# Graph attention, linear attention and experts in one kernel: projection pieces dealt to the sort's steps, the keys' sum as a Gram column, squared keys scaled on ScalarE

## The chip, the cores and the metric

The kernel is one program on one core of a Trainium2 chip. The metric is the device time of one launch in microseconds (us), the median of several runs. Engines are named as in the profile: PE (TensorE matmuls), PEld (its weight loads), DVE (VectorE), ACT (ScalarE), POOL (GpSimd) and SP (SyncE, which issues most DMAs).

## The reference

x holds 6,250 nodes of 256 values; there are 106,250 edges. Three blocks are added up:

```
xn = layernorm(x)
# gnn: h = xn W^T + b; per edge leaky_relu(a1[row] + a2[col]); softmax over each row's edges; sum of att * h[col]
# mix: q, k, v = split(xn W_qkv + b_qkv); q -= mean(q); k -= mean(k)
#      k2 = k*k / (sum(k*k) + 1e-7)          # per node
#      k2 = k2 / max(norm over the nodes, 1e-12)   # per channel
#      q2 = likewise, normed per node
#      out = (v + q2 (k2^T v) / sqrt(N)) W_out + b_out
x = x + gnn + mix
x = x + ffn(layernorm(x))                    # 8 experts, the best two of each node
```

What matters here is the mix block's key side. Since v is linear in xn, k2^T v is worked out from the Gram product k2^T xn (256 x 256) and from the sum of k2 over the nodes, which carries v's bias; the norm over the nodes needs the sum of k2 squared.

## The kernel before

The first stage does two independent things at once. **The sort**: all edges are sorted by destination bucket as a bitonic network on a 128 x 896 tile. `first_vector` runs it on DVE. The first 28 exchanges (k = 1 to 7, the loop with `done`) stay within a partition's row; the text calls this the lane stage. Then k = 8 to 17 follow: for each k the tile is turned by seven 128 x 128 transposes on PE (`turn_all`, L523) after DVE has signalled `to_rows` (L1013), lifted out of PSUM by ACT and DVE (`lift`, L871 and L872), put through k - 8 exchanges (`exchange`, L864 and L865: a min and a max), turned back after `to_cols` (L982), lifted, and put through six more. That makes 20 turns in ten rounds; one more turn after the last round brings the sorted keys back (L1013 again). An exchange needs the one ahead of it; `negate` (L860) flips signs between rounds. Meanwhile ACT counts the rows of each bucket by 48 Sign passes over the 128 x 896 tile (`bucket`, L581), whose result DVE needs before the first turn (L918).

**The projections**: 49 tiles of 128 nodes go through layer norm, transposition and the products with W. Their work is cut into 252 numbered pieces ("slots"): slot s does step lag of tile i where s = 5 i + lag. So five slots make one tile's worth of work on each engine. PE: lag 1 transposes xn (L470, L471), lag 3 the q and k product (L498, L500), lag 4 the h product (L507), lag 5 the v product (L514, L516), lag 7 transposes q2 (L490, L491), lag 11 the Gram product (L477) with the keys' sum (L480: two products with a column of ones) and the squares' sum (L483). ACT: lag 0 xn (L599), lag 2 xn transposed (L625), lag 4 k squared (L606), lag 5 q squared (L613), lag 6 its square (L619), lag 8 q2 transposed (L631), lag 9 kn squared (L637). DVE: lag 5 h (L766), lag 6 base (L772), lag 7 the key's reciprocal sum (L776, L778), lag 8 kn = k2 times that (L788), and the statistics of a later tile (L704, L706).

Every engine runs its slots in order, in places fixed by hand: one per exchange of the last LANE = 10 lane exchanges, GAP = 6 after each turn's signal, and one per exchange after a lift. ACT does EARLY = 2 of a GAP's slots before it lifts. Before the first slot DVE prepares the weights (`fold`, L720 to L755, now after 18 lane exchanges); PE's first slot waits for it (`wcat_ready`). ACT does buckets 1 to 10, the first `deviations` (L588), buckets 11 to 26, then a slot and two buckets at a time.

After the sort `tables_tensor` and `mix_tensor` run on PE (L1087, L1090, L1042), `mix_vector` copies the Gram product out of PSUM (L1050), a barrier of PE, DVE and ACT follows (L198), and then come the gather stage (878 indirect DMAs by POOL, L1135), routing and experts, which the change does not touch.

Of the kernel before, what the change touches and what calls it, by code (L numbers as in the profile page):

```python
# [16 lines left out]
ALU = mybir.AluOpType  # L17
# [42 lines left out]
def build(nc, x, src, dst, w_h, w_hT, b_h, w_a, b_a, w_qkv, w_vT, b_qkv, w_out, b_out, b_cols, w_router, w13, w2, out):  # L60
    assert (E + NBK * 127) // P <= USED <= GT <= SW and 0 < REST <= G and ROWS6 < PAD0 and (2 * N + NE * 127) // P <= MT
    ctx = ExitStack()
    with ctx:
# [139 lines left out]
        xn = [take(2, C) for _ in range(4)]  # L203
# [116 lines left out]
        gram_ps, ksum_ps = psum[2], psum[3][:, 0:4]  # L320
# [8 lines left out]
        LANE, GAP, EARLY = 10, 6, 2  # L329
# [83 lines left out]
        def first_pool(pool):  # L413
# [15 lines left out]
            pool.memset(bias_parts[:, :], 0.0)  # L429
            pool.memset(eps[:, :], EPS)  # L430
# [10 lines left out]
        def first_tensor(pe):  # L441
# [3 lines left out]
            def fold():  # L445
# [15 lines left out]
                mm(gram_ps, ident[:, :], zeros[:, 0:512], start=True, stop=False, skip_group_check=True)  # L461
                mm(ksum_ps, ident[:, :], zeros[:, 0:4], start=True, stop=False, skip_group_check=True)

            def piece(s):
# [73 lines left out]
            for k in range(8, 18):  # L538
# [6 lines left out]
                slots(GAP + k - 7)  # L545
                pe.wait_ge(S("to_cols"), k - 7)
                turn_all(cols_ps, turn_r[(k - 8) % 2], "cols_turned")
                slots(GAP + 7)
# [26 lines left out]
        def first_scalar(act):  # L575
# [14 lines left out]
            def piece(s):  # L590
# [4 lines left out]
                if i is not None:  # L595
# [3 lines left out]
                    a(xn[i % 4][:, :], x_in[i % XR][:, :], ACT.Identity, scale=rstd[:, i:i + 1], bias=shift_x[:, i:i + 1])\  # L599
                        .then_inc(S("xn_ready"), 1)  # L600
                i = tile_at(s, 4)
                if i is not None:
                    act.wait_ge(S("qk_done"), i + 1)
                    if i > 1:
                        act.wait_ge(S("kn_ready"), i - 1)
                    a(k2[i % 2][:, :], qk_ps[:, C:2 * C], ACT.Square, accum_out=k2s[:, i:i + 1]).then_inc(S("k2_ready"), 1)  # L606
# [20 lines left out]
                if i is not None:  # L627
# [14 lines left out]
            for b in range(1, 11):  # L642
                bucket(b)
            act.wait_ge(S("pool_filled"), 1)
            deviations(0)
            for b in range(11, 27):
                bucket(b)
            for j in range(LANE):
                slots(1)
                bucket(27 + 2 * j)  # L650
                bucket(28 + 2 * j)
            for b in range(27 + 2 * LANE, NBK):
                bucket(b)
            act.wait_ge(S("hist_ready"), NBK - 1)
            for k in range(8, 18):
# [22 lines left out]
                slots(GAP - EARLY + k - 7)  # L678
# [6 lines left out]
                slots(GAP - EARLY + 7)  # L685
# [11 lines left out]
        def first_vector(dve, o):  # L697
# [59 lines left out]
            def piece(s):  # L757
# [24 lines left out]
                i = tile_at(s, 8)  # L782
                if i is not None:
                    dve.wait_ge(S("k_steps"), k_steps(i + 1))
                    if i > 1:
                        dve.wait_ge(S("gram_done"), i - 1)
                        dve.wait_ge(S("kn2_ready"), i - 1)
                    v.tensor_scalar(kn[i % 2][:, :], k2[i % 2][:, :], rk[:, i:i + 1], None, ALU.mult).then_inc(S("kn_ready"), 1)  # L788
# [109 lines left out]
            for k in range(1, 8):  # L898
                for j in range(k - 1, -1, -1):
# [5 lines left out]
                    if done == 15:  # L905
                        norms(0)
                    if done == 28 - LANE:
# [39 lines left out]
            for k in range(8, 18):  # L947
# [12 lines left out]
                if D <= P:  # L960
                    w = SW if D < P else 6 * P
                    lift(to[:, 0:w], rows_ps[:, 0:w], *parts(D), 1)
                elif D == 2 * P:
                    lift(to, rows_ps, lambda x: x[:, 512:640], lambda x: x[:, 768:896], 0)
                    lift(to, rows_ps, lambda x: x[:, 0:256], lambda x: x[:, 256:512], 1)
# [951 lines left out]
```

## Time and profile before

| | us |
|---|---|
| median of 3 runs | 2784.69 (2780.03 to 2786.13) |
| the profiled execution | 2785.58 |
| its span on the core | 2783.9 |
| start to the first turn | 77.39 |
| first turn to the last turn back | 316.7 |
| last turn back to the turn after the sort | 14.65 |
| rest of the span | 2375.1 |

The span is cut where PE starts turns (L523): these are the points at which the sort passes from DVE to PE. The projections must keep within the same stretches, so each stretch is as long as the later of the two needs. The busy shares of a stretch tell which engine has little left to give; the idle time listed for an engine tells what it waited for.

### The profile page before, as it was taken

How to read it: one execution, taken by the hardware profiler on the slowest of the kernel's cores; microseconds unless marked ns; L12 is line 12 of the kernel's file. 1: busy time of each engine (PE TensorE's matmuls, PEld its weight loads, DVE VectorE, ACT ScalarE, POOL GpSimd, SP SyncE). 2: the span in 40 equal slices, each digit the busy share in tenths (PEclk: the TensorE clock that was granted, in tenths of full speed). 3: DMA queues.
4: the chain of work that ended last, by engine and by line, in shares of the span. 5: the costliest groups of instructions: out<-in, count | busy, mean ns of one | idle time of the engine just before them, and what ended most of it. 6: DMA issues, size and time to landing. Idle time of an engine off the chain costs nothing.

```text
span 2783.9 us, 47456 instructions
## 1 busy us (share of the span) xinstructions
PE 2298.1 (83%) x12677; PEld 1887.0 (68%) x12677; DVE 1806.7 (65%) x6112; ACT 1255.5 (45%) x3763; POOL 1131.0 (41%) x1153
## 2 busy tenths in 40 slices
PE   2899994888788877787887788642999999999998
PEld 1667663566566655565665566432899999999997
DVE  8667774777777777777777777653555555555553
ACT  7444435555555555555555555442222222222222
POOL 0000006666666666666666664156122222222222
PEclk7999996877766888878787767555999999999999
DMA  2233323333344343343443336455122222222222
GB/s 73 88 109 105 97 74 103 106 103 106 105 107 109 106 106 107 106 107 107 109 106 106 99 100 70 147 182 180 31 36 35 35 35 36 35 35 36 35 36 28
DMA packets 141253, 239.21 MB, mean 86 GB/s; under 512 B 27089, under 2 KB 100562, under 8 KB 140230
## 3 DMA queue, kind: packets, MB, share of 16 engines
q0 software_dynamic: 62352, 142.72, 23.0%
q1 hardware_dynamic: 78646, 93.50, 10.9%
q8 instruction: 110, 1.80, 0.3%
q14 instruction: 145, 1.19, 0.1%
HBM read 175.97 MB, written 60.15 MB: 85 GB/s over the span
## 4 chain that ended last, share of the span: by engine, by line
PE 53%; DVE 16%; issue 14%; another core or an unknown queue 8%; DVEq 4%; ACT 2%; POOL 2%; DMA 1%; SPq 0%; POOLq 0%; ACTq 0%
PE psum L1680 18%; PE psum L1173 11%; PE psum L1713 10%; DVEq L1291 3%; DVE arena L1272 3%; PE psum L1164 2%; PE psum L500 2%; DVE arena L864 2%; DVE arena L865 2%; PE psum L1181 2%; DVE arena L1283 1%; DVE arena L1316 1%; PE psum L507 1%; POOL arena L1135 1%
## 5 line engine op out<-in xcount | busy, mean ns | idle before, releaser
L1135 POOL DMA_INDIRECT arena<-table,arena x878 | 850.0, 968 | 472.7 <-issue 234.1
L1173 PE MATMUL psum<-arena 128*128 128x257 f32 x1756 | 692.6, 525 | 242.9 <-DVE arena L1272 172.6
L1173 PEld LDWEIGHTS psum<-arena 128*128 128x128 f32 x1756 | 373.3, 246 | 457.0 <-issue 376.4
L1272 DVE SCALAR_TENSOR_TENSOR arena<-arena,psum 128x257 f32 x878 | 421.4, 480 | 333.5 <-remote 213.4
L1680 PE MATMUL psum<-arena 128*128 128x128 f32 x4620 | 551.5, 275 | 0.6 <-ACT arena L1735 0.6
L1680 PEld LDWEIGHTS psum<-arena 128*128 128x128 f32 x4620 | 541.9, 192 | 6.7 <-issue 0.9
L1817 POOL DMA_INDIRECT out<-arena x105 | 163.1, 1554 | 665.9 <-ACT arena L1742 616.3
L1200 ACT ACTIVATE arena<-arena 128x128 f32<-128x128 bf16 x880 | 281.1, 391 | 129.6 <-DVE arena L1286 60.3
L1713 PE MATMUL psum<-arena 128*128 x1260 | 290.5, 379 | 0.8 <-ACT arena L1742 0.8
L1213 ACT ACTIVATE arena<-arena 128x128 f32<-128x128 bf16 x880 | 281.2, 391 | 7.1
L1164 PEld LDWEIGHTS psum<-arena 128*128 128x128 f32 x1760 | 253.1, 218 | 24.2 <-issue 20.3
L1164 PE MATMUL psum<-arena 128*128 128x2 f32 x1760 | 238.8, 258 | 19.8 <-ACT arena L1221 19.3
L1713 PEld LDWEIGHTS psum<-arena 128*128 128x128 f32 x1260 | 230.4, 190 | 30.2 <-issue 1.2
L1208 ACT ACTIVATE arena<-arena 128x4 f32<-128x4 f32 x220 | 45.2, 205 | 427.7 <-DVE arena L1255 337.0
L1742 ACT ACTIVATE arena<-psum,arena 128x256 f32<-128x256 f32 x105 | 50.0, 476 | 370.6 <-PE psum L1713 370.6
L1776 DVE COPY arena<-arena 128x2560 f32 x105 | 157.1, 1496 | 77.3 <-issue 57.8
L1786 DVE TENSOR_TENSOR arena<-psum,arena 128x512 f32<-128x512 f32 x105 | 72.7, 693 | 179.4 <-ACT arena L1749 179.4
L1181 PEld LDWEIGHTS psum<-arena 128*128 128x128 f32 x880 | 143.0, 175 | 56.0 <-issue 32.0
L1181 PE MATMUL psum<-arena 128*128 128x128 f32 x880 | 169.0, 325 | 14.3 <-ACT arena L1200 13.9
L439 POOL COPY arena<-arena 128x2 f32<-128x2 f32 x49 | 16.7, 341 | 377.5 <-DVE arena L766 377.5
L1308 DVE TENSOR_REDUCE arena<-psum 128x4 f32<-128x512 f32 x220 | 150.3, 683 | 17.0 <-remote 9.5
L1286 DVE TENSOR_TENSOR arena<-arena 128x512 bf16<-128x512 bf16 x220 | 151.8, 690 | 0.5 <-issue 0.5
(333 smaller groups left out, 3045.5 us busy)
## 6 DMA issues: line engine op xcount, KB each, us to landing
mix_inputs<-arena SPq DMA_DIRECT2D x147, 128.0 KB
arena<-table,arena POOLq DMA_INDIRECT x878
arena<-expert_in SPq DMA_DIRECT2D x105, 129.0 KB
arena<-mix_inputs SPq DMA_DIRECT2D x49, 256.0 KB
arena<-in_w SPq DMA_DIRECT2D x6, 1364.0 KB
out<-arena SPq DMA_DIRECT2D x50, 128.0 KB
table<-arena SPq DMA_DIRECT2D x49, 129.0 KB
arena<-in_x SPq DMA_DIRECT2D x49, 128.0 KB
```

What stands on the lines that cost most here:

```text
L1135: pool.indirect_dma_start(rows_in[j][:, q * TW:(q + 1) * TW], None, table_d[:, :], bass.IndirectOffsetOnAxis(ap=col_all[:, t:t + 1], axis=0))\
L1164: last = mm(psum[2 + b][:, 2 * q:2 * q + 2], member[b][:, q * P:(q + 1) * P], lb[b][:, q:q + G + 2:G + 1], start=True, stop=True)
L1173: mm(psum[4 + q][:, 0:C + 1], weight[b][:, q * P:(q + 1) * P], rows_in[g][:, q * TW:q * TW + C + 1], start=True, stop=True).then_inc(S("pr ...
L1181: last = nc.tensor.transpose(psum[b][:, q * P:(q + 1) * P], masked[b][:, q * P:(q + 1) * P], ident[:, :])
L1200: a(masked[j % 2][:, q * P:(q + 1) * P], hot[j][:, q * P:(q + 1) * P], ACT.Copy, scale=a2s[j % 2][:, q:q + 1]).then_inc(S("masked_ready"), 1)
L1213: a(weight[b][:, q * P:(q + 1) * P], hot[(j - 3) % RING][:, q * P:(q + 1) * P], ACT.Copy, scale=wexp[b][:, q:q + 1]).then_inc(S("weight_re ...
L1272: v.scalar_tensor_tensor(here, here, alpha[(j - 5) % RING][:, q:q + 1], psum[4 + q][:, 0:C + 1], ALU.mult, ALU.add).then_inc(S("acc_done"), 1)
L1286: v.tensor_tensor(hot[j].rearrange("p (q r) -> p q r", q=G), iota_b.unsqueeze(1).to_broadcast([P, G, P]), lane_row[:, ds(i * G, G)].unsque ...
L1680: last = mm(to, weights(c), xst[i % 2][:, c * P:(c + 1) * P], start=(c == 0), stop=(c == 1))
L1713: last = mm(psum[6][:, 0:C], gg[i % 2][:, c * P:(c + 1) * P], w2_sb[:, bass.ds(e * (FC * C) + c * C, C)], start=(c == 0), stop=(c == FC - 1))
L1776: v.tensor_copy(to[:, :, 0:10 * P].rearrange("p k (m n) -> p k m n", m=2), of[:, :, :, FL:F])
L1817: pool.indirect_dma_start(out[:, :], bass.IndirectOffsetOnAxis(ap=slot_row[b][:, 0:1], axis=0), yo[b][:, :], None, compute_op=ALU.add).the ...
```

## The change

It does four things.

1. The slots are put in other places. LANE is 18, GAP is 3, and the exchanges after a lift get 1, 2, 1, 2, ... slots (`dealt`). ACT does 16 buckets ahead of `deviations`, then goes to the slots at once and deals the other 32 buckets over the 18 lane slots. `fold` comes after 10 lane exchanges.
2. The Gram product is formed the other way round: kn is the stationary operand, xn the moving one. xn's tiles get a 257th column of ones, so the 257th column of the product is the keys' sum, and the two one-column products of L480 go.
3. kn is made by ACT (Copy with a per-partition scale, lag 8) in place of DVE, and kn squared is made by ACT from k2 with the same scale, in place of from kn.
4. After the sort the Gram product, now transposed, is turned back by four PE transposes and copied once more, ahead of L1042.

```diff
-        xn = [take(2, C) for _ in range(4)]
+        xn = [take(2, C + 1) for _ in range(4)]
...
-        LANE, GAP, EARLY = 10, 6, 2
+        LANE, GAP, EARLY, BUCKETS = 18, 3, 2, 16
+
+        def dealt(step):
+
+            return 1 + step % 2
+
+        def phase_slots(steps):
+            return GAP + sum(dealt(e) for e in range(steps))
...
+            for j in range(4):
+                pool.memset(xn[j][:, C:C + 1], 1.0)
...
                     for c in range(2):
-                        mm(gram_ps[:, c * C:(c + 1) * C], xn[i % 4][:, c * P:(c + 1) * P], kn[i % 2][:, :],
+                        mm(gram_ps[c], kn[i % 2][:, c * P:(c + 1) * P], xn[i % 4][:, :],
                            start=False, stop=False, skip_group_check=True)
                     for c in range(2):
-                        mm(ksum_ps[:, c:c + 1], kn[i % 2][:, c * P:(c + 1) * P], ones[:, 0:1],
-                           start=False, stop=False, skip_group_check=True)
-                    for c in range(2):
-                        last = mm(ksum_ps[:, 2 + c:3 + c], kn2[i % 2][:, c * P:(c + 1) * P], ones[:, 0:1],
+                        last = mm(ksq_ps[:, c:c + 1], kn2[i % 2][:, c * P:(c + 1) * P], ones[:, 0:1],
...
+                i = tile_at(s, 8)
+                if i is not None:
+                    act.wait_ge(S("k_steps"), k_steps(i + 1))
+                    if i > 1:
+                        act.wait_ge(S("gram_done"), i - 1)
+                    a(kn[i % 2][:, :], k2[i % 2][:, :], ACT.Copy, scale=rk[:, i:i + 1]).then_inc(S("kn_ready"), 1)
                 i = tile_at(s, 9)
                 if i is not None:
-                    act.wait_ge(S("kn_ready"), i + 1)
                     if i > 1:
                         act.wait_ge(S("gram_done"), i - 1)
-                    a(kn2[i % 2][:, :], kn[i % 2][:, :], ACT.Square).then_inc(S("kn2_ready"), 1)
+                    a(kn2[i % 2][:, :], k2[i % 2][:, :], ACT.Square, scale=rk[:, i:i + 1]).then_inc(S("kn2_ready"), 1)
...
-                v.tensor_scalar(kn[i % 2][:, :], k2[i % 2][:, :], rk[:, i:i + 1], None, ALU.mult).then_inc(S("kn_ready"), 1)
...
-                    if done == 15:
+                    if done == 28 - LANE:
                         norms(0)
-                    if done == 28 - LANE:
                         fold()
...
             pe.wait_ge(S("gt_copied"), 1)
+            for cx in range(2):
+                for ck in range(2):
+                    last = nc.tensor.transpose(psum[2][:, cx * C + ck * P:cx * C + ck * P + P],
+                                               gt_sb[:, ck * C + cx * P:ck * C + cx * P + P], ident[:, :])
+            last.then_inc(S("gt_turned"), 1)
+            pe.wait_ge(S("gt_copied"), 2)
```

What this moves on the engines shows at three places. First DVE at the 10th lane exchange, where the tenth's max is followed by the next exchange before:

```order
L864 TENSOR_TENSOR arena<-arena 128x448
L865 TENSOR_TENSOR arena<-arena 128x448
L860 TENSOR_SCALAR arena<-arena 128x14x32
L864 TENSOR_TENSOR arena<-arena 128x28x16
L865 TENSOR_TENSOR arena<-arena 128x28x16
```

Now `norms(0)` (L721, L723) and `fold` (from L730) stand there, and the sort goes on after them:

```order
L867 TENSOR_TENSOR arena<-arena 128x448
L868 TENSOR_TENSOR arena<-arena 128x448
L721 RECIPROCAL arena<-arena 128x5
L723 SCALAR_TENSOR_TENSOR arena<-arena 128x5
L730 TENSOR_SCALAR arena<-arena 128x49
L732 TENSOR_REDUCE arena<-arena 128x2 x2
```

Second ACT from its first deviations (L588 before) to the copy of the first transposed tile (L625 before); the 128x896 rows are buckets:

```order
L581 ACTIVATE arena<-arena 128x896 x10
L588 ACT_TABLE_LOAD
L588 ACTIVATE arena<-arena 128x5
L581 ACTIVATE arena<-arena 128x896 x16
L599 ACTIVATE arena<-arena 128x256
L581 ACTIVATE arena<-arena 128x896 x4
L625 ACTIVATE arena<-psum 128x256
```

The same stretch now, with L606 for the first xn tile and L633 for the copy: 20 buckets stood between the deviations and the copy, now three do.

```order
L588 ACTIVATE arena<-arena 128x896 x16
L595 ACT_TABLE_LOAD
L595 ACTIVATE arena<-arena 128x5
L606 ACTIVATE arena<-arena 128x256
L588 ACTIVATE arena<-arena 128x896 x3
L633 ACTIVATE arena<-psum 128x256
```

Third PE, which before had its first nine slots between the first turn (19 rows) and the second; its last seven rows up to the second turn are these, with the Gram product as L477, L480 and L483:

```order
L516 MATMUL psum<-arena 128x256 x2
L470 MATMUL psum<-arena 128x128
L471 MATMUL psum<-arena 128x128
L477 MATMUL psum<-arena 128x256 x2
L480 MATMUL psum<-arena 128x1 x2
L483 MATMUL psum<-arena 128x1 x2
L523 MATMUL psum<-arena 128x128 x7
```

Now the whole way from the first turn to the second (L530 both) has four slots in it, and the Gram product is L487 and L490:

```order
L530 MATMUL psum<-arena 128x128 x7
L505 MATMUL psum<-arena 128x512
L507 MATMUL psum<-arena 128x512 x2
L514 MATMUL psum<-arena 128x259 x2
L521 MATMUL psum<-arena 128x256
L523 MATMUL psum<-arena 128x256 x2
L480 MATMUL psum<-arena 128x128
L481 MATMUL psum<-arena 128x128
L487 MATMUL psum<-arena 128x257 x2
L490 MATMUL psum<-arena 128x1 x2
L530 MATMUL psum<-arena 128x128 x7
```

## Rows read from the trace of the kernel before

**Rows 1.** Stretches: busy time of each engine, granted PE clock, DMA share, GB/s.
```profile
0.00:77.39 77.39, 20.66 (x61) 12.70 (x62) 62.81 (x158) 57.41 (x118) 4.16 (x24) 0.74 0.21 66
77.39:394.12 316.73, 300.83 (x1537) 225.28 (x1537) 220.53 (x603) 141.29 (x508) 16.02 (x47) 0.98 0.32 101
```
**Rows 2.** Waits of PE, 77 to 411 us: us in total, times, longest.
```profile
PE psum L523 <- DVEq L1013: 11.5, 9, 1.6
```
**Rows 3.** Timeline of PE, one tile at full clock: start, us, line.
```profile
306.20 0.27 PE L470 MATMUL psum<-arena 128*128 128x128 f32 x1
...
307.28 0.50 PE L480 MATMUL psum<-arena 128*128 128x1 f32 x4
307.64 0.58 PE L483 MATMUL psum<-arena 128*128 128x1 f32 x4
...
308.56 1.88 PE L500 MATMUL psum<-arena 128*128 128x512 f32 x4
...
312.12 0.27 PE L470 MATMUL psum<-arena 128*128 128x128 f32 x1
...
317.92 0.99 PE L523 MATMUL psum<-arena 128*128 128x128 f32 x7 [0.68 <-DVEq L982]
318.74 0.27 PE L514 MATMUL psum<-arena 128*128 128x256 bf16 x1
```
**Rows 4.** Timeline of ACT in the lane stage.
```profile
27.31 1.28 ACT L588 ACT_TABLE_LOAD   x1 [9.27 <-DVE arena L706]
...
28.81 1.03 ACT L581 ACTIVATE arena<-arena 128x896 bf16<-128x896 f32 x1
...
45.22 0.58 ACT L599 ACTIVATE arena<-arena 128x256 f32<-128x256 f32 x1
...
50.72 0.38 ACT L625 ACTIVATE arena<-psum 128x256 f32<-128x256 f32 x1 [0.82 <-PE psum L471]
...
72.23 0.20 ACT L581 ACTIVATION_READ_ACCUMULATOR arena<-arena 128x1 f32 x1
```
**Rows 5.** Timeline of DVE in the lane stage.
```profile
29.15 0.62 DVE L865 TENSOR_TENSOR arena<-arena 128x448 f32<-128x448 f32 x1
...
40.54 0.19 DVE L720 TENSOR_SCALAR arena<-arena 128x49 f32<-128x49 int32 x1
...
72.56 0.21 DVE L918 TENSOR_TENSOR arena<-arena 128x49 f32<-128x49 f32 x1 [8.13 <-ACT arena L581]
```
**Rows 6.** Timeline of PE, its first slot.
```profile
50.00 0.47 PE L470 MATMUL psum<-arena 128*128 128x128 f32 x1 [25.59 <-DVE arena L755]
```
**Rows 7.** Groups by line, 0 to 430 us: busy us, mean ns, idle before.
```profile
L599 ACT ACTIVATE arena<-arena 128x256 f32<-128x256 f32 x49 | 29.0, 592 | 0.0
...
L637 ACT ACTIVATE arena<-arena 128x256 f32<-128x256 f32 x49 | 20.0, 408 | 0.0
```
**Rows 8.** Timeline of DVE, an exchange and the kn slot behind it.
```profile
307.93 0.60 DVE L864 TENSOR_TENSOR arena<-arena 128x448 f32<-128x448 f32 x1
...
308.98 0.35 DVE L788 TENSOR_SCALAR arena<-arena 128x256 f32<-128x256 f32 x1
```
**Rows 9.** Timeline of PE around 165 us.
```profile
165.49 1.76 PE L523 MATMUL psum<-arena 128*128 128x128 f32 x7 [1.47 <-DVEq L1013]
...
167.46 3.62 PE L500 MATMUL psum<-arena 128*128 128x512 f32 x4
```
**Rows 10.** The stretch after that stall, columns as in rows 1.
```profile
165.00:171.00 6.00, 5.51 (x13) 3.30 (x14) 1.24 (x4) 0.00 (x0) 0.00 (x0) 0.50 0.14 44
```
**Rows 11.** Timeline of ACT, the xn of a tile.
```profile
305.23 0.59 ACT L599 ACTIVATE arena<-arena 128x256 f32<-128x256 f32 x1
```
**Rows 12.** Timeline of DVE, first lift after the last turn back.
```profile
399.88 0.62 DVE L871 TENSOR_TENSOR arena<-psum,arena 128x448 f32<-128x448 f32 x1
```
**Rows 13.** Timeline after the sort.
```profile
412.92 0.68 DVE L1050 COPY arena<-psum 128x512 f32<-128x512 f32 x1
...
413.65 3.51 PE L1042 MATMUL psum<-arena 128*128 128x256 f32 x8
```

More of the change, by code:

```diff
@@ L319, in build @@
         edge_ps = psum_all[0:NT, SW + NT + 1:SW + NT + 3]
[L320 removed]
+        gram_ps, ksq_ps = [psum[2][:, 0:C + 1], psum[3][:, 0:C + 1]], psum[3][:, C + 1:C + 3]
+        gram_all = psum_all.rearrange("p (b c) -> p b c", c=512)[:, 2:4, :]
         def halves(ap, d, h):
@@ L460, in fold @@
                 last.then_inc(S("folded"), 1)
-                mm(gram_ps, ident[:, :], zeros[:, 0:512], start=True, stop=False, skip_group_check=True)
-                mm(ksum_ps, ident[:, :], zeros[:, 0:4], start=True, stop=False, skip_group_check=True)
+                for c in range(2):
+                    mm(psum[2 + c][:, 0:C + 3], ident[:, :], zeros[:, 0:C + 3], start=True, stop=False, skip_group_check=True)
             def piece(s):
@@ L544, in first_tensor @@
                 turn_all(rows_ps, turn_t[first_turn if k == 8 else 0], "rows_turned")
-                slots(GAP + k - 7)
+                slots(phase_slots(k - 7))
                 pe.wait_ge(S("to_cols"), k - 7)
                 turn_all(cols_ps, turn_r[(k - 8) % 2], "cols_turned")
-                slots(GAP + 7)
+                slots(phase_slots(7))
             slots(SLOTS)
@@ L598, in piece @@
                         act.wait_ge(S("gram_done"), i - 3)
-                    a(xn[i % 4][:, :], x_in[i % XR][:, :], ACT.Identity, scale=rstd[:, i:i + 1], bias=shift_x[:, i:i + 1])\
+                    a(xn[i % 4][:, 0:C], x_in[i % XR][:, :], ACT.Identity, scale=rstd[:, i:i + 1], bias=shift_x[:, i:i + 1])\
                         .then_inc(S("xn_ready"), 1)
@@ L645, in first_scalar @@
             deviations(0)
-            for b in range(11, 27):
-                bucket(b)
+            rest = NBK - 1 - BUCKETS
             for j in range(LANE):
                 slots(1)
[L650 to L653, printed above, removed]
+                for b in range(BUCKETS + 1 + j * rest // LANE, BUCKETS + 1 + (j + 1) * rest // LANE):
+                    bucket(b)
             act.wait_ge(S("hist_ready"), NBK - 1)
@@ L677, in first_scalar @@
                 last.then_inc(S("rows_lifted"), 1)
-                slots(GAP - EARLY + k - 7)
+                slots(phase_slots(k - 7) - EARLY)
                 T = turn_t[0]
@@ L684, in first_scalar @@
                 a(halves(T[:, 512:SW], 64, 1), halves(cols_ps[:, 512:SW], 64, 1), ACT.Copy).then_inc(S("cols_lifted"), 1)
-                slots(GAP - EARLY + 7)
+                slots(phase_slots(7) - EARLY)
             slots(SLOTS)
@@ L961, in first_vector @@
                     w = SW if D < P else 6 * P
-                    lift(to[:, 0:w], rows_ps[:, 0:w], *parts(D), 1)
+                    lift(to[:, 0:w], rows_ps[:, 0:w], *parts(D), dealt(0))
                 elif D == 2 * P:
                     lift(to, rows_ps, lambda x: x[:, 512:640], lambda x: x[:, 768:896], 0)
-                    lift(to, rows_ps, lambda x: x[:, 0:256], lambda x: x[:, 256:512], 1)
+                    lift(to, rows_ps, lambda x: x[:, 0:256], lambda x: x[:, 256:512], dealt(0))
                 else:
-                    lift(to, rows_ps, lambda x: x[:, 0:384], lambda x: x[:, 512:896], 1)
-                of, turn = to, 1
+                    lift(to, rows_ps, lambda x: x[:, 0:384], lambda x: x[:, 512:896], dealt(0))
+                of, turn, step = to, 1, 0
                 while D > 1:
-                    D //= 2
+                    D, step = D // 2, step + 1
                     to = turn_r[turn]
                     if D < P:
-                        exchange(to, of, *parts(D), 1)
+                        exchange(to, of, *parts(D), dealt(step))
                     elif D == P:
                         o(v.tensor_copy(to[:, 768:896], of[:, 768:896]))
-                        exchange(to[:, 0:768], of[:, 0:768], *parts(D), 1)
+                        exchange(to[:, 0:768], of[:, 0:768], *parts(D), dealt(step))
                     else:
@@ L979, in first_vector @@
                         exchange(to, of, lambda x: x[:, 512:640], lambda x: x[:, 768:896], 0)
-                        exchange(to, of, lambda x: x[:, 0:256], lambda x: x[:, 256:512], 1)
+                        exchange(to, of, lambda x: x[:, 0:256], lambda x: x[:, 256:512], dealt(step))
                     of, turn = to, 1 - turn
@@ L987, in first_vector @@
                 of, turn = turn_t[0], 1
-                lift(of, cols_ps, *parts(64), 1)
+                lift(of, cols_ps, *parts(64), dealt(0))
                 for j in range(5, -1, -1):
@@ L996, in first_vector @@
                         o(v.tensor_reduce(small[0:1, 1:2], psum[7][0:1, 0:P], AX.X, ALU.min))
-                    exchange(turn_t[turn], of, *parts(1 << j), 1)
+                    exchange(turn_t[turn], of, *parts(1 << j), dealt(6 - j))
                     of, turn = turn_t[turn], 1 - turn
@@ L1028, in mix_scalar @@
             act.wait_ge(S("gt_copied"), 1)
-            nc.scalar.activation(kscale[:, :], ksum_ps[:, 2:4], ACT.Sqrt)
+            nc.scalar.activation(kscale[:, :], ksq_ps, ACT.Sqrt)
             act.wait_ge(S("q4_ready"), NT)
```

16 lines of the change are left out of this document (6 added, 10 removed).

## The prediction

> **What bounds the kernel now.** I read the stretches first, then the waits, then the timeline of one tile. The change touches the first 420 us of 2784; after it the same work starts earlier or later. From the first turn to the last turn back, PE is busy 300.8 of 316.7 us, DVE 220.5, ACT 141.3 [rows 1]. PE is the bound. Its stalls are mostly at the turns: 11.5 us in nine waits for DVE's signal before a turn to rows [rows 2]. Ahead of the first turn it is different: ACT's 48 buckets end last, and DVE sits idle for 8.13 us until they are counted [rows 5]. After the last turn back the bound is DVE's chain of lift and exchanges.
>
> **PE's account of the middle stretch.** A tile takes 312.12 - 306.20 = 5.92 us of PE, so a slot takes 1.184 us on average; a turn takes 318.74 - 317.92 = 0.82 us [rows 3]. Before, PE does slots 10 to 241 between the first turn and the last turn back: 232 slots, 274.7 us. Nineteen turns add 15.6. The stretch is 316.7, so 26.4 us are stalls, half clock and small gaps.
>
> **The change part by part.**
>
> The one-column products (L480) take 307.64 - 307.28 = 0.36 us a tile [rows 3]. The 257th column adds one column to 256, at L477's rate some 0.003 us a tile: nothing. L507 already moves 259 columns from rows of odd length at the same pace, so the odd width of xn should cost nothing either. A tile becomes 5.56 us, a slot 1.112.
>
> Lane stage. Now 18 slots are done before the first turn, and the signals count 245 slots at the last turn back: 227 in the middle stretch, 252.4 us. Against 274.7 that is **-22.3 us**: 16.7 from the columns and 5.6 from five slots fewer.
>
> What the moved slots cost in the lane stage. The tenth lane exchange ends at 29.77 [rows 5], the norms take 0.4 us, and the fold then takes 9.4 us (L720 at 40.54 [rows 5] to PE's start at 50.00 [rows 6]), so PE starts at 39.6 rather than 50.0. ACT's ten buckets ahead of the deviations leave it idle 9.27 us [rows 4]; six more now fit in there, 6.2 us won. But then ACT has only xn of tile 0 and three buckets before it needs PE's first transposition. A bucket takes (45.22 - 28.81) / 16 = 1.026 us [rows 4]. Norms at 30.2, xn 0.5, three buckets 3.1: ACT stands at 33.8 and waits until 39.6 + 0.7 (the 0.7 is 50.72 - 50.00 [rows 4, 6]) = 40.3. From there: 29 buckets, 29.8 us, and 23 small operations. The old lane stage gives the price of one: from 28.81 to 72.42, 43.6 us, less 38 buckets (39.0) and 0.82 idle, leaves 3.8 for ten, 0.38 each; 23 make 8.8. ACT ends at 78.9 against 72.42, and waits for PE at half clock (0.74 mean in this stretch [rows 1]) may add some. I take **+7 us**; the ends are +5 (small operations wholly overlapped with fewer waits) and +11 (PE at half clock needs about 31 us for its 18 slots and holds ACT up twice). DVE does not set this: its 18 exchanges of some 1.2 us and slots from 39.6 end near 70, inside its old idle time. If that cover were gone it would still be late by nothing.
>
> kn on ACT. It takes the per-partition scale. L599 has two per-partition operands and takes 592 ns, L637 none and takes 408 [rows 7], so one costs 92 ns: kn takes some 500 ns and the square of k2 some 500 in place of 408. ACT gains about 0.4 + 0.1 us a tile on some 2.9, in tiles of 5.6 us: not a bound by sum. In order, the place that counts is the burst after the q and k product: k2, kn2, xn. xn starts at 305.23 and takes 0.59, so it is there at 305.82, and PE wants it at 306.20 [rows 3, 11]: 0.38 us of room, of which the scale takes 0.09. Nothing, then. DVE loses an operation of 0.35 us a tile [rows 8].
>
> The Trainium skill, "ScalarE: Activation LUTs", rules for kernel authors, says multiplications belong on VectorE rather than ScalarE. By the single operation the trace agrees: 0.35 us on DVE [rows 8] against an estimated 0.50 on ACT. If the engine's own time counted, the move would cost 49 x 0.15 = 7 us; by the stretches it counts on neither engine.
>
> Stalls. In the old plan DVE has six slots to itself after each signal while PE has 7.1 us of work, and then one slot per exchange: 1.05 for the exchange (307.93 to 308.98 [rows 8]) plus about 0.38 of slot work (five slots hold h 0.34, base 0.33, reciprocals 0.3, kn 0.3 and statistics 0.6), 1.43 us against PE's 1.18. So PE first makes DVE wait and then waits for it. In the new plan three slots take PE 0.82 + 3.3 = 4.2 us, while DVE needs about 3 (turn, ACT's two slots and lifts); then 1.5 slots per exchange take PE 1.67 us and DVE 1.05 + 0.46 = 1.51. PE stays just behind DVE everywhere, so most of the 11.5 us at the turns should go. What stays: the half clock after the first turn, about 2.4 us, small gaps of 5, and a rest of stalls, since DVE's margin is only 0.16 us per exchange. I put the 26.4 at 16: **-10 us**. The ends are 12 (next to no stall) and 28 (nothing gained, and buckets() on DVE, some 4 us at k = 10 and 11, no longer covered by six slots).
>
> Last turn back. DVE lifts at 399.88 [rows 12], 5.8 us after the turn at 394.1, since a q and k product, an h and a v product lie in PE's queue ahead of what DVE's slots need. Now only the v product does: turn 0.82, v 0.97, DVE's and ACT's part about 0.8: 2.6 us. **-3 us**; three exchanges more without a slot between them cost 0.1 each and are in it. Ends -4 and -1.
>
> After the sort. Four transposes at half clock (1.76 / 7 = 0.25 each [rows 9]) and a copy of 0.68 us and two signals stand ahead of L1042, which starts when the copy before it is done [rows 13]. PE, ACT and DVE all go through the barrier behind it: **+2 us**, and 0 if the gathers, which start before the barrier, set the next stage's beginning.
>
> The sum: +7 - 22.3 - 10 - 3 + 2 = -26.3. Against the profiled execution's 2785.6 that is 2759.3; it lies 0.9 above the median, so I say **2759 us**.
>
> **Rivals.**
>
> (a) The stalls do not shrink. The margin of 0.16 us per exchange is small, and every turn still needs DVE's last slot, the sign flip and a signal. Then 26.4 stays: 2769; with the lane stage at +11, 2773. For it: the largest stall comes before the turns to rows, after DVE's `negate`, which has not moved. Against: DVE is lighter by 0.35 us a tile and busy only 220.5 of 316.7 us [rows 1].
>
> (b) ACT holds PE up. If kn or the scaled square makes xn later than the 0.38 us of room, each tile gains the excess: 0.3 us over makes 46 x 0.3 = 14 us, 2773. It decides from 0.38 us on; the estimate is 0.09. ACT also waits now for DVE's reciprocal in its own queue at lag 8, with q2's copy already ahead of it, but k2, kn2 and xn behind it; only a DVE more than two slots behind PE would show.
>
> (c) Slower than before. With only three slots after a turn PE runs dry until DVE's exchanges bring more, and after a stall of 1.47 us the trace shows the granted clock at 0.50 [rows 9, 10], 1.2 GHz: the turn took 1.76 instead of 0.99, the q and k product 3.62 instead of 1.88 [rows 3, 9], 2.5 us lost. If each turn loses that and 1.3 us of stall, 3.8 us each, the loss passes 26.3 us from the seventh turn; all nineteen give 2759 + 72 = 2831, twelve give 2805. Against: nine waits of 1.3 us on average stand there now [rows 2], and the mean granted clock of the stretch is still 0.98 [rows 1]. The Trainium skill, "TensorE: Matmul & The Clock Gate", says that an idle array falls back to the 1.2 GHz rate; the trace agrees [rows 10].
>
> (d) More than forecast: stalls down to 12, lane stage +5, no loss after the sort: 2785.6 + 5 - 22.3 - 14.4 - 4 = 2750. (e) The columns give nothing, because the weight load of L477 takes their place in the time: 2759 + 17 = 2776; against it, L480's own four weight loads go as well.
>
> **How the numbers follow.** Forecast 0.5 (2752 to 2766), (a) 0.2, (b) 0.06, (c) 0.06, (d) 0.13, (e) 0.05. The range 2746 to 2776 takes in (a), (d), most of (b) and (e), and leaves out (c) and the ends of (d): under 0.2. About 0.2%, 5.6 us, is what a measurement of this kernel can tell from no change. Faster takes the forecast, (a), (d) and nearly all of (b) and (e): 0.92. Same gets 0.03, slower 0.05, from (c).
>
> **What would show it.** ACT idle for some 6 us before its first copy of a transposed tile and the first turn near 84.5 rather than 77.4; PE's tile at 5.56 us; the last turn back some 25 us earlier than 394; PE's waits for L1013's line under 8 us; the first lift after the last turn back within 3 us; 2 us more before the barrier. Wrong would be: granted clock at half in many turns (c), PE waiting for ACT's xn in each tile (b), or a first turn after 90 us.

## The result, and the profile after

The changed kernel takes 2742.61 us (median of 6 runs, 2740.46 to 2746.01) where the kernel before takes 2785.19 (6 runs, 2780.03 to 2788.26) on the same chip: a ratio of 0.985, 95% interval 0.9838 to 0.9863. It is faster by 1.5%, as forecast in its direction, but by 42.6 us and not by 26, and so the time lies below the stated range. The profiled execution took 2745.03 us, with a span of 2743.3.

The gain, stretch by stretch:

| us | before | after | difference | forecast |
|---|---|---|---|---|
| start to the first turn | 77.39 | 83.96 | +6.6 | +7 |
| first turn to the last turn back | 316.7 | 271.5 | -45.2 | -32.3 |
| last turn back to the turn after the sort | 14.7 | 11.5 | -3.2 | -3 |
| rest of the span | 2375.1 | 2376.3 | +1.2 | +2 |
| sum | 2783.9 | 2743.3 | -40.6 | -26.3 |

Three of the four terms came out. The whole miss is in the middle stretch, 12.9 us. These are the stretches of the changed kernel, with the columns of [rows 1]:

```profile
0.00:83.96 83.96, 29.80 (x104) 19.57 (x105) 64.61 (x167) 62.00 (x134) 5.11 (x30) 0.81 0.27 85
83.96:355.48 271.52, 269.14 (x1317) 198.49 (x1317) 206.76 (x549) 160.70 (x544) 15.09 (x45) 0.99 0.35 111
355.48:366.97 11.49, 6.59 (x38) 4.74 (x36) 9.56 (x21) 4.51 (x14) 0.18 (x1) 0.98 0.10 34
```

In the middle stretch PE is now busy 269.1 of 271.5 us; before, 300.8 of 316.7 [rows 1]. It is saturated. The waits of PE from 83 to 368 us (us in total, times, longest) say the same, where [rows 2] had 11.5 us in nine waits for the signal before a turn to rows:

```profile
PE psum L530 <- DVEq L1015: 4.4, 3, 3.5
PE psum L530 <- DVEq L947: 3.3, 1, 3.3
PE psum L487 <- ACT arena L650: 1.4, 1, 1.4
PE psum L497 <- DVE arena L782: 1.3, 2, 0.8
```

L530 is the turn, L1015 the signal that was L1013. The 3.3 us for L947 are ahead of the first turn, before the middle stretch begins. Of its 4.4 us, 3.54 stand before the turn after the sort (below); the middle stretch has 0.8. PE waits once for ACT's scaled square (L650), after the last turn back, and from the first turn on it never waits for xn.

A tile of PE at full clock, in its timeline (start, us, line), against [rows 3]:

```profile
97.80 0.27 PE L480 MATMUL psum<-arena 128*128 128x128 f32 x1
...
98.02 1.03 PE L487 MATMUL psum<-arena 128*128 128x257 f32 x4
98.89 0.50 PE L490 MATMUL psum<-arena 128*128 128x1 f32 x4
99.25 0.31 PE L497 MATMUL psum<-arena 128*128 128x128 f32 x1
...
99.72 1.88 PE L507 MATMUL psum<-arena 128*128 128x512 f32 x4
...
103.29 0.27 PE L480 MATMUL psum<-arena 128*128 128x128 f32 x1
```

The tile takes 103.29 - 97.80 = 5.49 us, not the 5.56 of the forecast. The squares' products (L490), which stayed, take 99.25 - 98.89 = 0.36 us to the next instruction; in [rows 3] their counterpart L483 started at 307.64, and the transpose behind it 0.45 later. So 0.36 + 0.45 became 0.36.

The lane stage on ACT, against [rows 4]:

```profile
30.73 0.60 ACT L606 ACTIVATE arena<-arena 128x256 f32<-128x256 f32 x1 [1.32 <-DVE arena L723]
...
40.82 0.38 ACT L633 ACTIVATE arena<-psum 128x256 f32<-128x256 f32 x1 [6.42 <-PE psum L481]
...
54.65 0.51 ACT L645 ACTIVATE arena<-arena 128x256 f32<-128x256 f32 x1
...
57.45 0.51 ACT L650 ACTIVATE arena<-arena 128x256 f32<-128x256 f32 x1
...
77.85 1.06 ACT L588 ACTIVATE arena<-arena 128x896 bf16<-128x896 f32 x1
```

ACT runs out of buckets at 34.4 and sits idle for 6.42 us, until PE has transposed the first tile. PE starts at 40.10, after the fold. On DVE the histogram (L920) starts when ACT's last bucket is counted, 6.57 us later than in [rows 5], and with 8.30 us of idle time ahead of it DVE still sets nothing here:

```profile
79.13 0.21 DVE L920 TENSOR_TENSOR arena<-arena 128x49 f32<-128x49 f32 x1 [8.30 <-ACT arena L588]
```

Last turn back, PE and then DVE, against [rows 12]:

```profile
355.48 0.93 PE L530 MATMUL psum<-arena 128*128 128x128 f32 x7
...
358.21 0.62 DVE L874 TENSOR_TENSOR arena<-psum,arena 128x448 f32<-128x448 f32 x1
```

The first lift starts 2.7 us after the turn. After the sort, PE, DVE and ACT, against [rows 13]:

```profile
366.97 1.75 PE L530 MATMUL psum<-arena 128*128 128x128 f32 x7 [3.54 <-DVEq L1015]
...
371.85 1.12 PE L1043 MATMUL psum<-arena 128*128 128x128 f32 x4
373.00 0.69 DVE L1060 COPY arena<-psum 128x512 f32<-128x512 f32 x1 [1.21 <-PE psum L1043]
373.75 3.48 PE L1050 MATMUL psum<-arena 128*128 128x256 f32 x8 [0.78 <-DVE arena L1060]
379.95 10.74 ACT L1199 ACTIVATE arena<-arena 128x12642 f32<-128x12642 f32 x1 [7.40 <-issue]
```

The turning back (L1043) and its copy (L1060) cost 373.75 - 371.85 = 1.9 us. ACT's first work behind the barrier starts 379.95 - 366.97 = 12.98 us after the turn, where it was 11.1 before.

**Accounts of the middle stretch.** To compare kernels I take from the stretch what PE's work takes at full pace: the slots in it at a fifth of the tile, and 15.6 us of turns. The remainder holds stalls, half clock and gaps. Before, it was 26.4 us; now 271.5 - 227 x 1.098 - 15.6 = 6.7. So the -45.2 are -19.7 of remainder (forecast -10), and -25.5 of work (forecast -22.3). The first term is the one to explain.

Two parts of the remainder can be told from the trace. One is PE's listed waits in the stretch: 15.8 us before, 2.1 now. The other is half clock. Read in pieces of 2 us, the stretch before has a granted clock near 0.50 (1.2 GHz) behind the first turn and again from 164 to 171 us [rows 10], and now only behind the first turn. Each piece's time, times what its clock lacks to 1.00, gives what half clock costs: an estimated 5.8 us before and 3.1 now. That leaves 4.8 us before and 1.5 now that no row accounts for.

### The profile page after: what moved, and what is told of

Same layout as the page of the kernel before. It is cut to its first block, busy times and chain, and to the rows that moved or that the text cites. A ratio compares the mean times of both kernels' runs of the same rounds, so it can differ in the third digit from the quotient of the medians.

```text
span 2743.3 us, 47028 instructions
## 1 busy us (share of the span) xinstructions
PE 2274.7 (83%) x12485; PEld 1867.7 (68%) x12485; DVE 1794.5 (65%) x6064; ACT 1279.1 (47%) x3812; POOL 1130.9 (41%) x1157
## 3 DMA queue, kind: packets, MB, share of 16 engines
q1 hardware_dynamic: 78646, 93.50, 11.1%
## 4 chain that ended last, share of the span: by engine, by line
PE 54%; issue 15%; DVE 14%; another core or an unknown queue 8%; DVEq 4%; ACT 2%; DMA 1%; POOL 1%; SPq 0%; POOLq 0%; ACTq 0%
PE psum L1689 19%; PE psum L1182 10%; PE psum L1722 10%; DVEq L1300 3%; DVE arena L1281 3%; PE psum L507 3%; PE psum L1173 2%; PE psum L514 1%; PE psum L1190 1%; DVE arena L1292 1%; PE psum L523 1%; PE psum L487 1%; DVE arena L1325 1%; ACT arena L588 1%
## 5 line engine op out<-in xcount | busy, mean ns | idle before, releaser
L1217 ACT ACTIVATE arena<-arena 128x4 f32<-128x4 f32 x220 | 45.2, 205 | 417.8 <-DVE arena L1264 323.7
L1317 DVE TENSOR_REDUCE arena<-psum 128x4 f32<-128x512 f32 x220 | 150.3, 683 | 14.7 <-remote 6.7
L449 POOL COPY arena<-arena 128x2 f32<-128x2 f32 x49 | 16.6, 339 | 335.1 <-DVE arena L776 335.1
```

## The experiments

Three theories. T1: the remainder came from the places of the slots, and dealing them out is enough to end it. T2: it shrank because the work did, PE's by the columns and DVE's by kn. T3: it shrank because 18 slots stand ahead of the first turn. The runs below were made on three chips: the first four on one, the next four on another, the last three, each measured once, on a third. Each has its own comparison with the kernel before on its chip; there the kernel before takes 2807 to 2820 us, as what comes after the sort takes some 26 us longer, while the stretches of the sort repeat within about 1 us (the changed kernel's middle stretch is 271.5 us in one trace and 270.4 in another). "Remainder" and the cost of half clock are worked out as above.

### One part alone

Only the places (the change without its parts 2 to 4):

```diff
-        LANE, GAP, EARLY = 10, 6, 2
+        LANE, GAP, EARLY, BUCKETS = 18, 3, 2, 16
+        def dealt(step):
+            return 1 + step % 2
```

> The kernel before with only the new places of the slots (18 lane slots, gaps of 3, then 1, 2, 1, 2 per exchange, 16 buckets ahead, fold after 10 exchanges); Gram product and kn as before. Theory T1 (the stalls of PE at the turns went because the slots are dealt evenly): first turn near 84 us as in the changed kernel, the middle stretch loses 5 slots (5.9 us) and nearly all of its 15.8 us of listed stalls, so PE idles under 4 us there; the last stretch 3 us shorter; in all 2785 + 6.6 - 5.9 - 13 - 3 = 2770. Theory T2 (they went because DVE was made lighter, kn having left it): with kn still on DVE the stalls stay near 15 us or grow; in all about 2783.

Measured: 2787.01 us against 2814.27, a ratio of 0.9907 (0.9882 to 0.9932). The first turn is at 83.11 us, the middle stretch 289.1, the last one 11.6. PE's tile is 5.92 as before (two rows of its timeline, one tile apart):

```profile
96.70 0.27 PE L477 MATMUL psum<-arena 128*128 128x128 f32 x1
...
102.62 0.27 PE L477 MATMUL psum<-arena 128*128 128x128 f32 x1
```

Remainder: 289.1 - 227 x 1.184 - 15.6 = 4.7. With PE's work per tile unchanged and kn still on DVE, the stalls are gone. T1 holds, T2 falls. The 27.3 us gained are more than the 15 of T1's forecast, which took in the listed waits alone, where the remainder fell by 21.7.

Only the Gram column (parts 2 and 4):

```diff
-                        mm(ksum_ps[:, c:c + 1], kn[i % 2][:, c * P:(c + 1) * P], ones[:, 0:1],
-                           start=False, stop=False, skip_group_check=True)
```

> The kernel before with only the Gram product the other way round, its 257th column and the turning back after the sort; slots and kn as before. T1: PE is the bound and its work counts in full: a tile takes 5.48 us in place of 5.92, 46.4 tiles make -20.4, turning back +1.9: 2766. T2 (with the old places DVE's chain takes over as soon as PE is faster): PE's stalls at the turns grow from 15.8 us by half of what PE saves or more, to 25 us: 2776.

Measured: 2809.3 us against 2814.27, ratio 0.998 (0.9968 to 0.9992). PE's busy time in the middle stretch falls from 300.8 to 284.5, but the stretch only from 316.7 to 313.3, and its granted clock from 0.98 to 0.96 (columns of [rows 1]):

```profile
77.79:391.08 313.29, 284.47 (x1325) 208.39 (x1349) 220.32 (x603) 141.47 (x508) 16.02 (x47) 0.96 0.31 102
```

PE's waits from 78 to 420 us:

```profile
PE psum L523 <- DVEq L1013: 15.9, 9, 2.5
PE psum L490 <- DVE arena L772: 6.9, 7, 1.7
PE psum L523 <- DVEq L982: 5.7, 9, 0.8
```

The remainder is 313.3 - 232 x 1.098 - 15.6 = 43.0: with the old places, 232 x 0.086 = 20 us less work leave 16.6 us more remainder. That is the opposite of T2 as stated at the head of this section: less work on PE, and more waiting. Of the two forecasts made for this run the first fails (PE's work counts in full, 19 us less), and the second holds, by more than it said: PE's listed waits in the stretch grow from 15.8 to 26.9 us, and half clock costs an estimated 11.2 us where it cost 5.8.

Only kn on ACT (part 3):

```diff
+                    a(kn[i % 2][:, :], k2[i % 2][:, :], ACT.Copy, scale=rk[:, i:i + 1]).then_inc(S("kn_ready"), 1)
...
-                    v.tensor_scalar(kn[i % 2][:, :], k2[i % 2][:, :], rk[:, i:i + 1], None, ALU.mult).then_inc(S("kn_ready"), 1)
```

> The kernel before with only kn made by ACT and kn squared from k2. T1: PE's work is the same and DVE was not the bound, so little comes: 2780 to 2785. T2: the stalls were DVE's load; 0.3 us a tile less on DVE takes most of the 15.8 us: 2772.

Measured: 2810.42, ratio 0.9992 (0.9981 to 1.0003): no change that can be told. The middle stretch is 315.6, 1.1 less, which is no more than the same kernel's stretch differs by from trace to trace.

### The change without kn on ACT

> The changed kernel with kn on DVE again and kn squared from kn, all else as changed. T1: 0 to +3 us against the changed kernel, 2743 to 2746, and PE's listed stalls in the middle stretch stay under 6 us. T2: the stalls come back, +12 us: 2755.

Measured: 2770.68 against 2814.27, ratio 0.9852 (0.9828 to 0.9876). The first turn is at 82.35, 1.6 earlier than in the changed kernel, whose ACT has more to do ahead of it; the middle stretch is 272.6, 1.1 longer (2.2 longer than in the changed kernel's second trace, below). PE's listed waits in it are 4.1 us. The sort ends at 366.59 against 366.97. Moving kn to ACT gives and takes the same.

Added to the places alone, the Gram column now gives 2787.01 - 2770.68 = 16.3 us, where alone it gave 5.0. The column pays in full only when PE is the bound.

This pair shows too what the turning back costs. From the turn after the sort to ACT's first work behind the barrier it is 395.27 - 383.87 = 11.4 us with the places alone, and 379.93 - 366.59 = 13.3 here. From the same turn to the gather stage's first product (L1176, L1183 here) it is the same. Places alone, then this kernel:

```profile
383.87 1.76 PE L530 MATMUL psum<-arena 128*128 128x128 f32 x7 [3.24 <-DVEq L1016]
...
436.60 1.84 PE L1167 MATMUL psum<-arena 128*128 128x2 f32 x8 [17.13 <-ACT arena L1224]
438.30 3.77 PE L1176 MATMUL psum<-arena 128*128 128x257 f32 x8
```

```profile
366.59 1.75 PE L530 MATMUL psum<-arena 128*128 128x128 f32 x7 [2.67 <-DVEq L1016]
...
419.39 1.84 PE L1174 MATMUL psum<-arena 128*128 128x2 f32 x8 [15.72 <-ACT arena L1231]
421.09 3.35 PE L1183 MATMUL psum<-arena 128*128 128x257 f32 x7
```

438.30 - 383.87 = 54.4 and 421.09 - 366.59 = 54.5. PE's wait there is 17.13 us in one and 15.72 in the other: it takes up most of the 1.9 us. No loss from the turning back can be seen at this product.

### The changed kernel again, and with the old turns

The changed kernel on this chip, beside the next three:

> The changed kernel itself, beside the runs of the same chip. The sort's stages should repeat to some 0.2 us (first turn 84.0, middle stretch 271.5, last stretch 11.5), and the ratio to the kernel before should be that of the first comparison, 0.985. kn on ACT costs 1.6 us before the first turn and gives 1.1 back behind it, so this is not faster than the kernel with kn back on DVE: within 2 us of it.

Measured: 2769.78 us (2768.74 to 2770.26) against 2811.19, ratio 0.9851 (0.9834 to 0.9867). Middle stretch 270.4, remainder 5.6, sort's end 365.76.

Everything of the change, but six slots after a signal and one per exchange as before:

```diff
-        LANE, GAP, EARLY, BUCKETS = 18, 3, 2, 16
+        LANE, GAP, EARLY, BUCKETS = 18, 6, 2, 16
...
-            return 1 + step % 2
+            return 1
```

> The changed kernel with the old places between the turns (gaps of 6, one slot per exchange) and the new lane stage with its 18 slots. If the stalls went by the even dealing (T1), PE idles 20 us or more in the middle stretch as with the Gram product alone, and it takes about 290 us rather than 271.5, although there are only 235 slots in it; in all some 16 us slower than the changed kernel. If the 18 lane slots are what matters (T3: eight slots fewer between the turns), PE's idle time stays under 6 us and the time within 4 us.

Measured: 2806.69 us, ratio 0.9983 (0.9973 to 0.9992). The gain is gone but for 4.5 us. The middle stretch is 310.0, its remainder 310.0 - 232 x 1.098 - 15.6 = 39.7. T3 falls: its 18 slots stand ahead of the first turn here too. The slots in the stretch are 232, not the 235 of the expectation; between the first turn and the second there are seven of them, slots 18 to 24, and so there were in the kernel before (slots 10 to 16, seven and not nine). That the stretch grows by 39.6 us was more than I expected. The stretch, with the columns of [rows 1]:

```profile
83.83:393.80 309.97, 281.57 (x1309) 204.31 (x1332) 207.80 (x554) 164.43 (x551) 14.72 (x46) 0.96 0.30 98
```

How the time is lost shows around one turn, first on PE, then on DVE:

```profile
199.90 0.30 PE L497 MATMUL psum<-arena 128*128 128x128 f32 x1 [2.13 <-DVE arena L782]
...
200.37 3.44 PE L507 MATMUL psum<-arena 128*128 128x512 f32 x4
203.59 1.11 PE L530 MATMUL psum<-arena 128*128 128x128 f32 x7
204.54 1.04 PE L514 MATMUL psum<-arena 128*128 128x259 f32 x4
...
210.03 1.04 PE L514 MATMUL psum<-arena 128*128 128x259 f32 x4
...
216.97 0.98 PE L530 MATMUL psum<-arena 128*128 128x128 f32 x7 [0.43 <-DVEq L984]
```

```profile
207.75 0.59 DVE L874 TENSOR_TENSOR arena<-psum,arena 128x448 f32<-128x448 f32 x1
208.26 0.61 DVE L875 TENSOR_TENSOR arena<-psum,arena 128x448 f32<-128x448 f32 x1
211.10 0.43 DVE L776 TENSOR_TENSOR arena<-psum,arena 128x259 f32<-128x259 f32 x1 [2.22 <-PE psum L514]
211.44 0.61 DVE L867 TENSOR_TENSOR arena<-arena 128x448 f32<-128x448 f32 x1
```

DVE has lifted by 208.9 and could go on with the exchanges. But a slot stands ahead of them, and its h product (L514 at 210.03) comes five slots after the one that PE did right behind the turn. So the sort loses 2.2 us at this place, and PE waits in its turn for DVE: 0.43 us at the next turn (216.97), and 2.13 us ahead of L497 at 199.90. That such losses of the sort come back as waits of PE is read at this place; the table in the next section shows the two growing together. A wait can cost twice: behind the one of 2.13 us the q and k product (L507) takes 3.44 us, where [rows 3] have 1.88 for it, at a granted clock of 0.50 from about 200.5 to 203.5. Over the stretch PE's listed waits are 26.8 us and half clock costs an estimated 11.6; together that is nearly the whole remainder. DVE waits 82.2 us in this form (engine, line waited for: us in total, times, longest), in the changed kernel on this chip 30.6, and in the kernel before 73.2 (27 times, up to 5.5):

```profile
DVE arena L776 <- PE psum L514: 82.2, 29, 6.3
```

```profile
DVE arena L776 <- PE psum L514: 30.6, 29, 3.2
```

The two engines hold each other up in turn, and neither is the bound: PE is busy 281.6 of 310 us, DVE 207.8. That is also why the column alone gave so little.

### How many slots after a signal

Four slots, with 1, 2, 1, 1, 2, 1 per exchange; and two slots, with 2, 1, 2, 1, 2. Each was measured once.

```diff
-        LANE, GAP, EARLY, BUCKETS = 18, 3, 2, 16
+        LANE, GAP, EARLY, BUCKETS = 18, 4, 2, 16
...
+            return 1 + (step % 3 == 1)
```

```diff
-        LANE, GAP, EARLY, BUCKETS = 18, 3, 2, 16
+        LANE, GAP, EARLY, BUCKETS = 18, 2, 2, 16
...
+            return 1 + (step % 5 in (0, 2, 4))
```

> The changed kernel with four slots after a signal in place of three, and 1, 2, 1, 1, 2, 1 slots per exchange in place of 1, 2, 1, 2: 248 slots ahead of the last turn back against 245. The stretch is 270.4 with three, 310.0 with six. If DVE only needs the dealing to leave no stall, four slots do as well: PE has 0.82 + 4.4 = 5.2 us after a signal against about 3.5 of DVE's, so DVE waits 1.7 us a turn more, and per exchange PE has 1.48 us on average against DVE's 1.5: the stretch is 3 slots (3.3 us) longer plus up to 10 us of stalls, 274 to 284. If the places matter little as long as the slots are spread, 273. If the six were bad only through their number per turn, a straight line between 270 and 310 gives 283.

> The changed kernel with two slots after a signal in place of three, and 2, 1, 2, 1, 2 slots per exchange: 243 slots ahead of the last turn back against 245. This is the point where the third rival (PE runs dry after a turn and falls to half clock) should show: PE has 0.82 + 2.2 = 3.0 us after a signal, DVE about 3 with its turn, ACT's slots and lifts. If that is still enough, the stretch is 2 slots shorter, 268 to 269, and the clock stays at 1.00. If PE runs dry it loses 0.5 us at each of nineteen turns, 280, and more than 300 if the granted clock falls to 0.50 there. I expect 268 to 274.

| slots after a signal | 2 | 3 | 4 | 6 |
|---|---|---|---|---|
| middle stretch, us | 268.9 | 270.4 | 279.4 | 310.0 |
| slots in it | 225 | 227 | 230 | 232 |
| remainder, us | 6.3 | 5.6 | 11.3 | 39.7 |
| PE's listed waits, us | 2.6 | 2.1 | 4.9 | 26.8 |
| half clock, us (estimate) | 1.5 | 1.6 | 2.5 | 11.6 |
| DVE waits for L514, us | 18.6 | 30.6 | 52.2 | 82.2 |
| turn after the sort at, us | 366.9 | 365.8 | 373.5 | 404.7 |

Three slots are few enough; from four on the remainder grows with the waits of DVE. The 279.4 lies inside the 274 to 284 forecast for four slots, and not far from the straight line's 283. The slots after a signal and the slots per exchange change together in all four kernels, so these runs don't tell the two apart. Two are no worse for PE either, and the granted clock stays at 0.99 over the stretch; what the shorter stretch gives goes again after the last turn back (13.9 us against 11.5). The third rival's point, where PE would run dry after each turn, was not reached with two.

### What the one-column products cost

The places alone, and the products of L480 left out, so that the output lacks the keys' sum:

```diff
-                        mm(ksum_ps[:, c:c + 1], kn[i % 2][:, c * P:(c + 1) * P], ones[:, 0:1],
-                           start=False, stop=False, skip_group_check=True)
```

> The kernel before with the new places of the slots, and without the keys' sum: the two one-column products a tile of L480 are left out, so the output lacks v's bias part. The 257th column is not there either. It prices what the Gram column replaces. 45.4 tiles lie in the middle stretch, which was 289.1 us (PE busy 288.3) with the same places and the products in. If the two products cost what their rows span (0.36 us a tile), the stretch is 289.1 - 16.5 = 272.6. If the squares' products behind them also shrink from 0.45 to 0.36, the saving is 0.45 a tile and PE's busy time falls to about 268, the stretch to 269 to 271. If the 257th column itself is dear (0.05 us a tile or more), this kernel's PE busy time is 2 us or more below the 267.6 of the kernel with the column and kn on DVE. I expect busy 267 to 269 and the column free.

Two rows of PE's timeline, one tile apart:

```profile
120.94 0.27 PE L477 MATMUL psum<-arena 128*128 128x128 f32 x1
...
126.42 0.27 PE L477 MATMUL psum<-arena 128*128 128x128 f32 x1
```

The tile is 5.48 us, as with the column (5.49), against 5.92: the products cost 0.44 us a tile, and the 257th column nothing that can be seen. The stretch is 273.9 us, above both forecasts of 272.6 and 269 to 271, against 272.6 measured for the same kernel with column (kn on DVE in both). Half clock behind the first turn costs an estimated 3.0 us in one and 1.4 in the other, which covers that difference. PE's busy time is 268.4 against 267.1, as expected between 267 and 269. That a tile without the products is 5.48 to 5.49 us is so in three kernels; why the products behind L480 take 0.45 us with it ahead of them and 0.36 without was not tried.

### Better than both

ACT's 6.42 us of idle time ahead of the first transposed tile can be filled: seven more buckets there, and the other 25 dealt over the lane slots.

```diff
+            done = BUCKETS + 7
+            for b in range(BUCKETS + 1, done + 1):
+                bucket(b)
```

> The changed kernel with seven more buckets right behind the first deviations, the other 25 dealt over the 18 lane slots. ACT then has work while it waited 1.3 us for the norms and 6.4 us for PE's first transposition. If ACT's chain of buckets sets the first turn, it comes 7 us earlier, at 77, and the launch is 7 us shorter; if DVE or PE at half clock set it as well, less than 4 us.

Measured: 2763.62 us (2762.0 to 2764.6), ratio 0.9828 (0.9812 to 0.9845), where the changed kernel beside it takes 2769.78: 6.2 us less. The first turn is at 78.78, 5.1 earlier, where the expectation had 77. ACT's wait for the first transposed tile, and DVE's histogram:

```profile
ACT arena L633 <- PE psum L481: 1.7, 1, 1.7
```

```profile
73.95 0.21 DVE L923 TENSOR_TENSOR arena<-arena 128x49 f32<-128x49 f32 x1 [4.56 <-ACT arena L588]
```

The same with kn back on DVE:

> The same with kn on DVE and kn squared from kn. ACT has 1.6 us less to do before the first turn: first turn at 75.5, middle stretch 272.6; 1 us shorter than with kn on ACT if the buckets are still last, 1 us longer if DVE's 18 exchanges have become the end.

Measured: 2765.35 us, ratio 0.9834 (0.9817 to 0.985). The first turn comes 0.5 us earlier, at 78.24 and not at the 75.5 of the expectation, and the middle stretch is 1.8 longer: again nothing to choose between the places of kn.

## Why the prediction was right and wrong

- **Lane stage, +7: right.** +6.6. ACT's idle time before the first transposed tile is 6.42 us (forecast 6.5), the histogram starts at 79.13 (ACT done at 78.9). PE started at 40.10, not 39.6, and ACT ran out of buckets at 34.4, not 33.8; the two half microseconds cancel in the wait.
- **kn on ACT, nothing: right.** L645 and L650 take 503 and 499 ns, as worked out. From the first turn on PE never waits for xn; ahead of it PE waits 4.5 us for L606, which costs nothing, as ACT's buckets end last there. Between the kernels with kn on either engine the first turn moves by 0.5 to 1.6 us one way and the middle stretch by 1.1 to 2.2 the other. The single operation is dearer on ACT (0.50 against 0.35 us), and the whole does not show it. The Trainium skill, "ScalarE: Activation LUTs", rules for kernel authors, would have the multiplication on VectorE; by the runs with kn on either engine, that makes no difference here.
- **Columns and slots, -22.3: the size was off.** The tile became 5.49 us and not 5.56. I priced L480 by the time until the next instruction, 0.36 us, and took the 0.45 of L483 behind it as fixed. The run without L480 shows 0.44 for the removal. Over 45.4 tiles that is 3.2 us of the miss.
- **Stalls, -10: this step failed.** It put the remainder at 16 us, as half clock of 2.4, "small gaps of 5, and a rest of stalls", which makes 8.6, with a lower end at 12. It came to 6.7: half clock of an estimated 3.1, listed waits of 2.1, and 1.5 for which no row accounts. The places alone bring it to 4.7. This is 9.7 us of the miss. The premises are borne out by the waits: PE was to stay "just behind DVE everywhere", and in the middle stretch DVE waits 32.0 us in 29 waits for PE's h product, PE 2.1 us for DVE. From them followed that next to no stall stays. I kept half of the stalls all the same, because the margin of 0.16 us per exchange looked small, and took small gaps of 5 for something that no order of slots could end. And the old stall at 165 us had cost half clock as well, 2.5 us by the forecast's own reading under (c), which its account of what the new places save does not name.
- **Last turn back, -3: right.** -3.2; the first lift comes 2.7 us after the turn (2.6).
- **After the sort, +2: right at the barrier, but it does not count.** The 1.9 us are there, and the gather stage's first product does not see them. The forecast named this case and gave it the lesser place. The rest of the span is 1.2 us longer, which is near the forecast by luck, and its cause stays open. The kernel before reaches its first product of the gather stage 52.7 us after the turn (461.50 - 408.77), the changed kernel after 54.1, and every other kernel here after 54.2 to 54.6, with the turning back or without it and with either places; so neither of these makes the difference.
- **Rivals.** (a), stalls that stay, and (c), half clock at the turns, did not come: the granted clock is 0.99 over the stretch. Half clock came where (c) did not look for it, with six slots after a signal and a lighter PE (0.96). The stall of 1.47 us on which (c) rests [rows 9] was the second of two; the one ahead of it, of 1.16 us, is the row below. (b) did not come either. (e) fell by the run without the products. (d), more than forecast, was the one, and even its 2750 was too high, by 5 against the profiled execution: it took 12 us for the remainder and 0.36 for the columns.

```profile
163.61 0.30 PE L490 MATMUL psum<-arena 128*128 128x128 f32 x1 [1.16 <-DVE arena L772]
```

## What to carry to other kernels

When two engines walk the same numbered work in fixed order, compare how long each has from one signal to the next, and put behind a signal only as many pieces as the other engine's own time there covers: with four in place of three the stretch grew by 9 us (3.3 of them for three more slots in it), with six by 40. If by those margins one engine is never waited for, forecast the stretch at its full pace, plus the half clock behind the first turn (here 1.4 to 3.1 us), and don't keep part of the old stalls. And where each engine waits for the other in turn, lighter work buys little until the places are right: the same columns were worth 5 us before and 16 after.

## What was not expected of the hardware

- Two groups of one-column fp32 products back to back (4 instructions each) take 0.36 + 0.45 us, one group alone 0.36: the second group, not the first, is what has its price raised.
- The idle time that the profile lists does not hold all that a stretch loses. Listed idle time of PE fell by 13.7 us in the middle stretch (15.8 to 2.1, without the 3.3 before the first turn), the remainder by 19.7. Of the other 6 us an estimated 2.7 were half clock, behind a pair of stalls at 163 to 165 us, and for 3.3 no row accounts.
- From the turn after the sort to the end the changed kernel takes 2376.3 us on the first chip and 2767.7 - 365.8 = 2401.9 on another, with stretches ahead of it that agree within about 1 us: differences between kernels are safe only within one chip.
